# Projecting the keys and queries of two batches in one fp32r product, one pair of heads per stretch, in the second attention

**Profile.** One profiled execution on the slowest core, in us unless ns is written; L12 is line 12 of the kernel. 1 busy time (PEld: TensorE's weight loads), 2 busy tenths in 40 slices (PEclk: granted clock), 3 DMA queues, 4 the chain that ended last, 5 costly groups with the idle time before them and its releaser, 6 DMA issues. The chain is left out here.

```text
span 2431.3 us, 65112 instructions
## 1 busy us (share of the span) xinstructions
PE 2195.1 (90%) x20389; PEld 1816.0 (75%) x20389; DVE 1753.9 (72%) x4319; ACT 1544.0 (64%) x4429; POOL 792.8 (33%) x877
## 2 busy tenths in 40 slices
PE   2999997899979999999999999999999999697707
PEld 1666666788868888888888888888888888575407
DVE  6888886688856666666676666666666667487896
ACT  2777775333326777777777777777777777446955
POOL 2888883000003333333333333333333333340000
PEclk9999997699989999999999999999999999899958
DMA  3221110000000000000000000000000000000004
GB/s 108 77 71 42 43 45 6 0 1 0 0 3 6 5 5 5 5 5 5 5 4 5 5 5 5 5 4 5 5 5 5 5 5 3 4 0 1 0 0 138
DMA packets 77636, 39.34 MB, mean 16 GB/s; under 512 B 15969, under 2 KB 75234, under 8 KB 77586
## 3 DMA queue, kind: packets, MB, share of 16 engines
q1 hardware_dynamic: 77296, 38.66, 5.7%
q10 hardware_dynamic: 290, 0.07, 0.0%
HBM read 30.31 MB, written 8.39 MB: 16 GB/s over the span
## 5 line engine op out<-in xcount | busy, mean ns | idle before, releaser
L1284 POOL TENSOR_TENSOR a_probs<-a_probs,a_rden 128x410 f32<-128x410 f32 x512 | 446.2, 872 | 927.9 <-DVE a_rden L1307 927.9
L1408 ACT ACTIVATE a_probs<-bank,a_negmax 128x205 f32<-128x205 f32 x1024 | 436.8, 437 | 50.1 <-DVE a_negmax L1301 47.3
L1301 DVE TENSOR_REDUCE a_negmax<-bank 128x2 f32<-128x410 f32 x512 | 274.2, 576 | 150.4 <-PE bank L1492 150.3
L1416 ACT COPY a_turned_probs<-bank 128x512 f32<-128x512 f32 x256 | 150.0, 586 | 276.2 <-PE bank L1501 275.9
L1517 PE MATMUL bank<-a_turned_probs,a_v 128*64 128x128 f32 (+1 forms) x4096 | 281.5, 278 | 1.6 <-DVE a_turned_probs L1313 0.8
L1501 PE MATMUL bank<-ident,a_probs 128*128 128x128 f32 (+1 forms) x2048 | 280.1, 280 | 0.0
L1517 PEld LDWEIGHTS bank<-a_turned_probs,a_v 128*64 128x64 f32 (+1 forms) x4096 | 219.8, 136 | 67.0 <-issue 50.1
L1501 PEld LDWEIGHTS bank<-ident,a_probs 128*128 128x128 f32 (+1 forms) x2048 | 221.1, 144 | 27.4 <-issue 0.3
L1408 ACT ACTIVATION_READ_ACCUMULATOR a_probs<-bank,a_negmax 128x1 f32 x1024 | 211.6, 207 | 0.0
L1307 DVE RECIPROCAL a_rden<-a_den 128x2 f32<-128x2 f32 x512 | 84.1, 164 | 152.7 <-ACT a_probs L1408 141.6
L1348 DVE TENSOR_TENSOR a_k_lo<-bank,a_k_hi 128x412 fp32r<-128x412 f32 x256 | 149.5, 584 | 53.6 <-ACT a_k_hi L1441 53.6
(11 more groups left out here) (308 smaller groups left out, 5695.7 us busy)
## 6 DMA issues: line engine op xcount, KB each, us to landing
a_ctx<-in_ctx SPq DMA_DIRECT2D x128, 38.5 KB
a_ctx_by_row<-in_ctx SPq DMA_DIRECT2D x128, 38.5 KB
x_parked<-x SPq DMA_DIRECT2D x64, 64.0 KB, 1.6
x<-x_parked SPq DMA_DIRECT2D x16, 256.0 KB, 2.8
out_x<-x SPq DMA_DIRECT2D x16, 256.0 KB, 2.4
a_mask<-in_mask SPq DMA_DIRECT2D x16, 154.0 KB, 2.5
a_ctx_by_row<-in_ctx SPq DMA_DIRECT2D x64, 26.0 KB
a_ctx_by_row<-in_ctx SPq DMA_DIRECT2D x64, 25.5 KB
```

What stands on the lines that cost most here:

```text
L1284: nc.gpsimd.tensor_tensor(probs[:, s % 4, :, :], probs[:, s % 4, :, :], rden[:, 2 * s:2 * s + 2].unsqueeze(2).to_broadcast([P, 2, J]), ALU ...
L1301: nc.vector.tensor_reduce(negmax[:, 2 * d:2 * d + 2, e], two(SCORES[d % 2][e])[:, :, 0:J], AX.X, ALU.max, negate=True).then_inc(max_done, 1)
L1408: x = nc.scalar.activation(probs[:, s % 4, e, :], two(SCORES[s // 2 % 2][e])[:, s % 2, 0:J], ACT.Exp, bias=negmax[:, s, e:e + 1], accum_ou ...
L1416: nc.scalar.copy(turnedP[:, s % 4, :, :, :], TURNED[s % 4][:, :].rearrange("p (k h t) -> p k h t", k=2, h=2)).then_inc(kept_by_act, 1)
```

**Old kernel.**

- median of 3 runs: 2433.26 us (2432.92 to 2434.55)
- the profiled execution: 2433.11 us, span 2431.3 us
- TensorE matmul busy over the span: 2195.1 us, 90%
- VectorE, ScalarE, GpSimd busy: 1753.9, 1544.0, 792.8 us (72%, 64%, 33%)
- granted TensorE clock, mean: 0.96
- second attention, about: 720 to 2100 us of the span

**Task.**

```python
def _L1_xattn_ref(x, latents, ln_m_g, ln_m_b, ln_l_g, ln_l_b, Wq, Wkv, Wout):
    # x: context, 64 x 77 x 128; latents: normalised hidden rows, 64 x 128 x 128
    heads, dim_head = (16, 64)
    scale = dim_head ** (-0.5)
    x = layer_norm(x, ln_m_g, ln_m_b)
    lat = layer_norm(latents, ln_l_g, ln_l_b)
    q = lat @ Wq                                      # Wq: 128 x 1024
    kv_input = jnp.concatenate([x, lat], axis=1)      # 205 rows per batch
    k, v = jnp.split(kv_input @ Wkv, 2, axis=-1)      # Wkv: 128 x 2048
    q, k, v = (split_heads(q), split_heads(k), split_heads(v))
    dots = jnp.einsum('bhid,bhjd->bhij', q, k) * scale
    attn = jax.nn.softmax(dots, axis=-1)
    out = jnp.einsum('bhij,bhjd->bhid', attn, v)
    return out.transpose(0, 2, 1, 3).reshape(b, m, heads * dim_head) @ Wout
# and in the whole: x = x + _L1_xattn_ref(ctx_1024, _layernorm(x), ...)
```

**Modification.** The queries are now made of three fp32r products too, so the query weights are kept as a high and a low part. The rows (kv_hi, kv_lo) of two batches stand side by side, and one product makes the keys (412 columns) or the queries (256 columns) of one pair of heads for both batches; one such unit is made in each stretch, five units ahead of its use, and the first five before the loop. Rows are prepared three batches ahead. Keys, queries with rows, and values have one bank each (2, 0 and 1), and the turned probabilities take banks 1 and 0 in turn. The values of a stretch now come after the queries and, by their bank, after the copy of the even pair of turned probabilities by VectorE, in each stretch. The steps are unrolled by four batches instead of two.

```diff
-                nc.scalar.activation(T["wq"][:, 4 * k:4 * k + 4, :], bank[2 + k][:, :].rearrange("p (j c) -> p j c", j=4), ACT.Copy, scale=64 ** -0.5)
+                nc.scalar.activation(T["wq"][0][:, 4 * k:4 * k + 4, :], bank[2 + k][:, :].rearrange("p (j c) -> p j c", j=4), ACT.Copy,
+                                     scale=64 ** -0.5).then_inc(wq_hi, 1)
...
+            for k in range(2):
+                dve.wait_ge(wq_hi, k + 1)
+                nc.vector.scalar_tensor_tensor(T["wq"][1][:, 4 * k:4 * k + 4, :], bank[2 + k][:, :].rearrange("p (j c) -> p j c", j=4), 64 ** -0.5,
+                                               T["wq"][0][:, 4 * k:4 * k + 4, :].bitcast(F32), ALU.mult, ALU.subtract)
...
-        kv_hi = core.sb("a1_kv_hi", [P, 2, W], F32R)
-        kv_lo = core.sb("a1_kv_lo", [P, 2, W], F32R)
-        q_hi = core.sb("a1_q_hi", [P, 8, P], F32R)
-        q_lo = core.sb("a1_q_lo", [P, 8, P], F32R)
-        k_hi = core.sb("a1_k_hi", [P, 8, W], F32R)
-        k_lo = core.sb("a1_k_lo", [P, 8, W], F32R)
+        kv_hi = core.sb("a1_kv_hi", [P, 2, 2, W], F32R)
+        kv_lo = core.sb("a1_kv_lo", [P, 2, 2, W], F32R)
+        q_hi = core.sb("a1_q_hi", [P, 9, 2, P], F32R)
+        q_lo = core.sb("a1_q_lo", [P, 9, 2, P], F32R)
+        k_hi = core.sb("a1_k_hi", [P, 9, 2, W], F32R)
+        k_lo = core.sb("a1_k_lo", [P, 9, 2, W], F32R)
...
-        QUERIES, ROWS, NUM, SCORES = bank[0], bank[1], bank[3], (bank[4:6], bank[6:8])
-        KEYS = (bank[2], bank[1], bank[0], bank[1])
-        VALUES = (bank[2], bank[2], bank[2], bank[1])
-        TURNED = (bank[1], bank[2], bank[0], bank[2])
+        NUM, SCORES = bank[3], (bank[4:6], bank[6:8])
+        QUERIES, ROWS = bank[0][:, 0:256], bank[0][:, 256:256 + J]
+        KEYS, VALUES = bank[2][:, 0:2 * W], bank[1]
+        TURNED = (bank[1], bank[0])
+        FIRST = 5
+        FIRST_ROWS = (bank[3][:, 0:J], bank[4][:, 0:J], bank[5][:, 0:J])
+        FIRST_KEYS = tuple(bank[k][:, 0:2 * W] for k in (2, 6, 7, 1, 2))
+        FIRST_QUERIES = tuple(bank[k][:, 0:256] for k in (0, 3, 4, 5, 0))
         Y = NUM[:, 0:P]
...
+        def unit(n, k, d):
+            u, ahead = 4 * n + FIRST + d, 4 * k + FIRST + d
+            if isinstance(u, int) and u >= 4 * NB:
+                return None
+            return u, ahead % 8, ahead // 8 % 2
+        def place(c, odd):
+            return 8 if c == 0 and odd else c
+        def last_use(u, c):
+            return u - c - 3 + c // 2 if c else u - 11
...
+            def low_rows(t, pair, p):
                 dve.wait_ge(kv_hi_ready, t + 1)
-                wait(dve, k_done, 4 * (t - 1))
-                wait(dve, v_done, 4 * (t - 1))
-                nc.vector.tensor_tensor(kv_lo[:, p, :], kv[:, p, 0:W], kv_hi[:, p, :].bitcast(F32), ALU.subtract).then_inc(kv_lo_ready, 1)
-
-            def low_queries(n, c):
-                dve.wait_ge(q_hi_ready, 2 * n + c + 1)
-                wait(dve, scores_done, 4 * n + 2 * c - 2)
-                nc.vector.tensor_tensor(q_lo[:, 4 * c:4 * c + 4, :], QUERIES[:, :].rearrange("p (i t) -> p i t", i=4),
-                                        q_hi[:, 4 * c:4 * c + 4, :].bitcast(F32), ALU.subtract).then_inc(q_lo_ready, 1)
-
-            def low_keys(n, d):
-                dve.wait_ge(k_hi_ready, 4 * n + d + 1)
-                wait(dve, scores_done, 4 * n + d - 3)
-                nc.vector.tensor_tensor(k_lo[:, 2 * d:2 * d + 2, :], two(KEYS[d])[:, :, 0:W],
-                                        k_hi[:, 2 * d:2 * d + 2, :].bitcast(F32), ALU.subtract).then_inc(k_lo_ready, 1)
+                wait(dve, v_done, 4 * (t - 3))
+                nc.vector.tensor_tensor(kv_lo[:, pair, p, :], kv[:, p, 0:W], kv_hi[:, pair, p, :].bitcast(F32), ALU.subtract).then_inc(kv_lo_ready, 1)
+            def low_queries(u, c, odd, source):
+                at = place(c, odd)
+                dve.wait_ge(q_hi_ready, u + 1)
+                wait(dve, scores_done, last_use(u, c))
+                nc.vector.tensor_tensor(q_lo[:, at, :, :], source.rearrange("p (b t) -> p b t", b=2),
+                                        q_hi[:, at, :, :].bitcast(F32), ALU.subtract).then_inc(q_lo_ready, 1)
+            def low_keys(u, c, odd, source):
+                at = place(c, odd)
+                dve.wait_ge(k_hi_ready, u + 1)
+                wait(dve, scores_done, last_use(u, c))
+                nc.vector.tensor_tensor(k_lo[:, at, :, :], source.rearrange("p (b j) -> p b j", b=2),
+                                        k_hi[:, at, :, :].bitcast(F32), ALU.subtract).then_inc(k_lo_ready, 1)
...
+                        if unit(n, k, d):
+                            low_keys(*unit(n, k, d), KEYS)
+                            low_queries(*unit(n, k, d), QUERIES)
+                    if d == 1 and t is not None:
+                        scale_rows(t, q, ROWS)
                     if d == 2 and late is not None:
...
+            scale_rows(0, 0, FIRST_ROWS[0])
+            normal_rows(1, 1)
+            low_rows(0, 0, 0)
+            scale_rows(1, 1, FIRST_ROWS[1])
+            normal_rows(2, 0)
+            low_rows(1, 0, 1)
+            scale_rows(2, 0, FIRST_ROWS[2])
+            low_rows(2, 1, 0)
+            for c in range(FIRST):
+                low_keys(c, c, 0, FIRST_KEYS[c])
+                low_queries(c, c, 0, FIRST_QUERIES[c])
+            pipelined_by_four(dve, NB, 1, step)
...
+                        if unit(n, k, d):
+                            high_keys(*unit(n, k, d), KEYS)
+                            if d == 1 and t is not None:
+                                act.wait_ge(turned, t + 1)
+                            high_queries(*unit(n, k, d), QUERIES)
...
+            def scores(n, k, d):
+                if k % 2 == 0:
+                    pe.wait_ge(q_lo_ready, 4 * n + 2 * d + 2)
+                    pe.wait_ge(k_lo_ready, 4 * n + 2 * d + 2)
                 wait(pe, exp_done, 8 * n + 2 * d - 2)
                 for i in range(2):
+                    at = place(2 * d + i, k // 2 % 2)
                     for a, b in ((q_hi, k_hi), (q_hi, k_lo), (q_lo, k_hi)):
                         for e in range(2):
                             rows = slice(64 * e, 64 * e + 64)
...
+                            mm = pe.matmul(two(SCORES[d % 2][e])[:, i, 0:W], a[rows, at, k % 2, :], b[rows, at, k % 2, :],
                                            start=(a is q_hi and b is k_hi), stop=(a is q_lo))
...
+            def values(n, k, j):
+                if j == 0:
+                    kept(pe, n - 1, 6)
                 else:
...
+                    kept(pe, n, 2 * j - 2)
+                half, block = divmod(j, 2)
+                at, rows = BLOCKS[block]
+                pair, p = k // 2 % 2, k % 2
                 w = slice(512 * half, 512 * half + 512)
...
+                three_products(pe, VALUES[0:rows, :], (kv_hi[:, pair, p, at:at + rows], kv_lo[:, pair, p, at:at + rows]),
                                (T["wv"][0][:, w], T["wv"][1][:, w]), True, True).then_inc(v_done, 1)
...
+            def queries(c, odd, to):
+                three_products(pe, to, (T["wq"][0][:, c, :], T["wq"][1][:, c, :]),
+                               (kv_hi[:, odd, :, 0:P], kv_lo[:, odd, :, 0:P]), True, True).then_inc(q_done, 1)
+            def keys(c, odd, to):
+                three_products(pe, to, (T["wk"][0][:, c, :], T["wk"][1][:, c, :]),
+                               (kv_hi[:, odd, :, :], kv_lo[:, odd, :, :]), True, True).then_inc(k_done, 1)
+            def turn_rows(t, to):
                 pe.wait_ge(xn_ready, t + 1)
                 pe.wait_ge(cn_ready, t + 1)
...
+                pe.transpose(to[:, 0:P], xn[:, :], T["ident"][:, :])
+                pe.transpose(to[:, P:J], cn[:, :], T["ident"][0:S, 0:S]).then_inc(turned, 1)
...
+            def step(batch, k):
+                late, n, t = batch(-1), batch(0), batch(3)
                 for d in range(4):
+                    following = None
                     if n is not None:
...
+                        following = unit(n, k, d)
+                        scores(n, k, d)
+                        before = 4 * n + FIRST + d
+                        pe.wait_ge(q_lo_ready, min(before, 4 * NB) if isinstance(n, int) else before)
+                    if d == 2 and t is not None:
+                        pe.wait_ge(kv_ready, 2 * t + 2)
                     if d < 2 and late is not None:
                         turn_probs(late, 5 + 2 * d)
                     if d >= 2 and n is not None:
                         turn_probs(n, 2 * d - 3)
+                    if n is not None:
+                        wait(pe, v_kept, 4 * n + d)
+                    if n is None and d == 0:
+                        pe.wait_ge(v_kept, 4 * late + 4)
                     if d == 0 and late is not None:
                         turn_probs(late, 6)
                     if d and n is not None:
                         turn_probs(n, 2 * d - 2)
...
+                    if following:
```

(141 more changed lines are left out.)

15 lines of the change are left out of this document (1 added, 14 removed).

**Effect.** Run time went down by 0.63%.

The changed kernel takes 2418.59 us (2417.18 to 2419.76, 4 runs) against 2433.82 us (4 runs): a ratio of 0.9937 (95% interval 0.992 to 0.9955), 15.2 us faster. The forecast was 35 us.

The account below looks back on a forecast made before the run. The prediction took TensorE to bound the second attention: 2433 less 64 us of products, plus 30 of stall and 4 of fill, some 2403, taken as 2398 us since the stall may be partly hidden; range 2366 to 2428.

Parts of the forecast that it names:

- Twelve key products of 412 columns save 0.7 us a batch: Second attention, TensorE: 24 key products taking 2.96 us a batch become twelve taking 2.2 us, 0.7 us less.
- Twelve query products save 0.3 us: Second attention, TensorE: query records of 1.6 us a batch become twelve fp32r products of 256 columns taking 1.4 us.
- TensorE sets the pace in this stage: Second attention: TensorE is busy 1360 of 1380 us, so work leaving its queue shortens the run unless other engines become late.
- The values wait for VectorE's even copy in stretch 1, and 0.3 to 0.6 us a batch is given back: Second attention: values stall behind VectorE's copy, late because it normalises the next rows first; 19 to 38 us in all.
- 4 us for the longer fill: Before the loop: the longer fill and the low part of the query weights cost 4 us more, an estimate.
- The rival: Single banks for keys, queries and values stall TensorE 0.3 us in each of 256 stretches, giving 2450 us; slower: chance 0.08.

**Why the prediction was wrong.**

The direction was right, and the time, 2418.6 us, was inside the range of 2366 to 2428, but the gain was 15.2 us where 35 were forecast (2433 to 2398). The forecast took 64 us of products out, gave 30 us of waiting and 4 us of fill back, and took 5 us more off because the waiting might be partly hidden.

The main cause of the outcome: the new products save 0.74 us a batch on TensorE (47 us in all, where 64 were forecast), and half of that is given back, since TensorE's waits grew from 0.48 to 0.86 us a batch.

The 0.74 us is the distance between two kernels that have lost nearly all of these waits: the kernel before with one ScalarE copy (of the numerators, the outputs of the weighing) moved to the front of stretch 0 needs 20.87 us a batch, and the changed kernel with the same move and with VectorE's copy of the even pair of turned probabilities halved needs 20.13. The starts of the products in the two kernels themselves give nearly the same, 0.37 us for the keys and 0.34 for the queries.

The sum per batch is -0.74 for the products, +0.86 for the waits of the changed kernel (20.99 - 20.13) and -0.48 for those that the kernel before had (21.35 - 20.87): -0.36 us, times 64 is -23 us. The longer fill adds 5.9 us. That makes -17 us; measured were -15.2 us.

These are batches between two turns of the loop. With the turns in, a batch fell by 0.32 us in the mean (21.34 to 21.02), which comes to 15 us. In the changed kernel as it is the turns hardly count; in the one with both edits they do (0.15 us a batch, 20.27 instead of 20.13), so its 2371.1 us is about 9 us, an estimate, above what the missing waits alone would give.

Step by step:

- **Twelve key products of 412 columns save 0.7 us a batch.** This is the step that failed, mis-sized by 0.33 us a batch, 21 us in all. By the starts in the traces the keys take 2.60 us a batch where they took 2.97: 0.37 us less. The rate of 0.18 to 0.19 us was right. But from the first product behind the transposes to the second it takes 0.27 us, so that a stretch takes 0.65 instead of 0.74 us. The forecast priced the 24 old products at 0.12 us, a mean with this start-up in it (they follow each other at 0.11), and the 12 new ones at 0.18, with hardly any. The start-up is not time lost: the first product starts only 0.03 us behind the last transpose, where transposes follow each other at 0.11, so its interval holds the rest of that transpose. Without it, 24 times 0.11 less 12 times 0.19 is 0.4 us; with the 0.34 of the queries that is the 0.74 us again.
- **Twelve query products save 0.3 us.** Right as a figure: 0.34 us by the traces (0.81 and 0.98 us in two stretches, now some 0.36 in each of four). It had some luck, since the forecast's terms, 1.6 less 1.4 us, give 0.2; the old queries took 1.79 us.
- **TensorE sets the pace in this stage.** Half right. It was busy 1360 of 1380 us, but 0.48 us a batch of waiting was hidden in that: moving one ScalarE copy made the kernel before 33 us faster (2433.9 to 2400.8) without touching TensorE. Records of products overlap and their ends are modelled, so 98.6% busy did not mean that nothing was waited for. Such waits are seen in the starts: 0.45 us from the last value product to the turned rows, where 0.23 is usual.
- **The values wait for VectorE's even copy in stretch 1, and 0.3 to 0.6 us a batch is given back.** The size of what was given back is near (0.38 us more waiting than before), the place is not, so the size was luck. With the even copy halved in the changed kernel the time fell by about 7 us, not by 19 to 38, because another wait covered this one: in stretch 0 the weighing stands 0.67 us until ScalarE has copied the numerators. ScalarE does that behind the copy of an odd pair, two exponentials and both high parts. The change made TensorE's work ahead of the weighing 0.5 us shorter, and by putting the high part of the queries ahead of the copy it made the copy end 0.28 us later (4.24 instead of 3.96 us after the start of the stretch). With that copy at the front of the stretch, where ScalarE idles 1.1 us, the changed kernel took 2391.2 us, 27.4 less; and only then halving VectorE's copy brought its 20 us (2371.1). Its wait lies not in stretch 1 alone (0.16 us) but also in stretches 0 and 3 (0.13 and 0.08 us); the stretch with the output projection did not change. The halving also takes 0.27 us a stretch off VectorE's work, and no run tells that apart from the earlier release of the bank.
- **What the forecast left out.** The same late copy of the numerators cost the kernel before 0.48 us a batch too, one stretch later, by way of VectorE. The change took that wait away and put the one in stretch 0 in its place; the forecast had neither, and they nearly cancel: with the copy early in both kernels the change is worth 9.6 us (2400.8 to 2391.2) instead of 15.2. The forecast also left out the turn of the loop, of four batches instead of two. In the changed kernel it costs 0.05 to 0.3 us once in four batches; with the copy early ScalarE starts up to 1.4 us late at each turn, which costs the changed kernel 0.1 us a batch and the kernel before nothing. The 9.6 us have that in them.
- **4 us for the longer fill.** 5.9 us by the traces: 5.0 for three batches of rows and five units ahead of the first scores, 0.9 ahead of the stage, where the low part of the query weights is made.

The rival, that single banks would make TensorE wait 0.3 us in each stretch and turn the gain into a loss, did not come true: the long wait, in stretch 0, is for the numerators, and the values' wait for their bank, with that one out of the way, cost 0.08 to 0.16 us in three of the four stretches.

The price of a short product can be checked against a page. By the Trainium skill, "TensorE: Matmul & The Clock Gate", section "LDWEIGHTS (loading the stationary operand)", a weight load takes its columns divided by 1.2 in ns whatever the rows; for 128 columns I estimate 107 ns from that. The starts in the traces agree: products of 206 columns with weights of 128 rows follow each other at 0.11 us, and the scores' products, which have weights of 64 rows and start in pairs, one on each half of the rows, have 0.11 us from pair to pair. One product of 412 columns costs 0.19 us, and the two of 206 that it replaces cost 0.22 us: these 0.03 us, twelve times a batch, are all that joining two batches saves. By the distances at 256 and 512 columns (0.12 and 0.23 us) a product of 206 columns would take 0.10 us if its time followed its columns, an estimate, so the floor is most of the 0.03 us.

**What to carry to other kernels.**

When a change shortens the leading engine's part of a pipelined stage, list for each of its waits when the releasing instruction ends, counted from the start of the stretch, and compare that with the new, earlier moment at which it is asked for; price the waits that are already there as well, from gaps between starts and not from the busy share. A copy that stands late in another engine's order, though its input has been ready for long, is worth moving first: here that one move was worth 27 us in the changed kernel and 33 us in the one before, about twice the change. Price products by the distance at which they follow each other, and leave the first one behind a different kind of work out of the mean, for the old and the new alike. To learn what a change of products is worth, remove the nearest wait in both kernels and compare again, and look in both traces for what the removal brings out: here it was the turn of the loop.

**What the runs showed of the hardware that was not expected.**

VectorE's normalising of 128 rows from SBUF to SBUF took 0.97 us with 16 columns and 1.01 us with 128 while GpSimd scaled probabilities in SBUF, and 0.29 and 0.34 us while GpSimd stood; it ended within 0.1 us of GpSimd's instruction. By the Trainium skill, "SBUF — State Buffer", section "Who interferes with whom", a VectorE instruction in a 2-port mode, which tensor_scalar can enter, contends with GpSimd for a pair of ports that they share; one of them holds the pair for its whole instruction, and the other is fully blocked. The traces agree in the blocking. The page has whoever issues first take the pair; here VectorE's record begins 0.07 us ahead of GpSimd's, and it is still VectorE that was held.

A wait that is released just in time is not free. In stretch 0 of the changed kernel the first value product starts 0.14 us behind the last query product and the second 0.34 us behind the first; with VectorE's even copy halved it is 0.12 and 0.23 us. So 0.02 us of standing at the first product cost some 0.12 us by the second. In stretch 3 it is 0.14 and 0.29 against 0.12 and 0.23. A long distance between the first two is no sign of a wait by itself: behind the output projection it is 0.31 us in the kernel before too, where the first value product starts 0.03 us behind the last product of the projection.
